# A fused gate/up/down block on eight cores: the first two gate tiles interleaved with the normalisation

## The chip, the cores and the metric

One Trainium2 chip, all eight cores, each running the same program on its own 1024 tokens (of 4 x 2048). The metric is device time in microseconds (us) of the slowest core. No core talks to another; each reads all the weights.

## The reference, cut to what matters

```python
xn = _layernorm(x, axis=-1)                       # x: (4, 2048, 4096) f32
attn = jnp.einsum('bsi,oi->bso', xn, weight) + bias        # weight (4096, 4096)
gate = jax.nn.silu(jnp.einsum('bsd,od->bso', xn, gate_w) * gate_s)   # gate_w (11008, 4096) int
up   = jnp.einsum('bsd,od->bso', xn, up_w) * up_s                    # up_w   (11008, 4096) int
ffn  = jnp.einsum('bsd,od->bso', gate * up, down_w) * down_s         # down_w (4096, 11008) int
return x + attn + ffn
```

## The kernel before

Tokens lie along the free axis and features along the partitions, so that the transposed activation `xnT` holds 32 k-tiles (KT = 32) of 128 features by 1024 tokens in bf16. The program has four stages, and in each the order of an engine's work is the order in which it is written; the engines meet through semaphores that are written out by hand.

**Statistics.** POOL's queue loads `xnT` in eight transfers of four k-tiles, VectorE (DVE) squares them into `hld`, and TensorE (PE) sums the values and the squares over the partitions with a column of ones, into `psA`. The mean and the reciprocal deviation are then spread to all partitions by matmuls with a row of ones, into `psB`, and VectorE copies them to `m_bc` and `r_bc`.

**Normalisation.** VectorE takes the 32 k-tiles in nine groups (XG = 2, 2, 4, 4, 4, 4, 4, 4, 4 k-tiles): a subtraction (L364, L379) into `hld`, a multiplication (L372, L384) back into `xnT`, and one increment of `s_xnv` for each group. Of the gate/up stage's work, TensorE can do in this time what needs only the groups that are ready.

**Gate and up.** 86 tiles (JT = 86) of 128 hidden features. For tile jt, PE runs 64 matmuls with the gate panel (L267, L269) into the lower half of a PSUM tensor, then 64 with the up panel (L276, L278) into its upper half. Even tiles use `psA`, odd tiles `psB`. Each matmul has 128x128 weights and streams 512 tokens, so that a k-tile takes two. The gate's last matmul increments `s_pg`, the up's last one `s_pu`. ScalarE (ACT) turns the gate half into `silu_t` (L435, after `s_pg`, and after the tile before has left `silu_t`, `s_hv`), VectorE multiplies it with the up half (L395, after `s_pu` and `s_si`), and each two tiles are stored to HBM in `hbf`. From tile 2 on PE waits for `s_si` and `s_hv` of tile jt - 2 before it writes the PSUM tensor anew. POOL's queue loads the panels, two deep (`gpan`, `upan`): gate panel jt waits for `s_pg` to reach jt - 1, up panel jt for `s_pu` to reach jt - 1, in this order in one queue. The panels of tiles 0 and 1 wait for nothing and are queued right behind the loads of `xnT`.

**Attention and down.** Eight passes of four output tiles: for each output tile 64 matmuls on `xnT` (L294, L296), then for each of the 86 hidden tiles eight matmuls on `hld` (L316, L318), two for each of the four PSUM slots, with `hld` and `dpan` read through rings from HBM.

In the gate of tile 0 every k-tile waits for its group before its two matmuls; the up of tile 0, the gate of tile 1 and the up of tile 1 follow:

```python
for kt in range(KT):
    if jt == 0:
        t.wait_ge(s_xnv, XGOF[kt])
```

Of the kernel before, what the change touches and what calls it, by code (L numbers as in the profile page):

```python
# [12 lines left out]
NTOK = 1024  # L13
D = 4096
DI = 11008
KT = 32
JT = 86
# [7 lines left out]
XG = [2, 2, 4, 4, 4, 4, 4, 4, 4]  # L25
XG0 = [0, 2, 4, 8, 12, 16, 20, 24, 28]
XGOF = []
# [11 lines left out]
def build_program():  # L39
# [17 lines left out]
    xnT = sb("xnT", [128, KT * NTOK], BF16)  # L57
# [4 lines left out]
    gpan = sb("gpan", [128, 2 * KT * 128], BF16)  # L62
    upan = sb("upan", [128, 2 * KT * 128], BF16)
# [13 lines left out]
    psA = ps("psA", [128, 2048])  # L77
    psB = ps("psB", [128, 2048])
# [4 lines left out]
    s_wgp = [sem("s_wg0"), sem("s_wg1")]  # L83
    s_wup = [sem("s_wu0"), sem("s_wu1")]
# [6 lines left out]
    s_pg = sem("s_pg"); s_pu = sem("s_pu"); s_pa = sem("s_pa")  # L91
    s_pdh = sem("s_pdh"); s_sq = sem("s_sq"); s_sq2 = sem("s_sq2")
    s_si = sem("s_si"); s_vc = sem("s_vc"); s_vst = sem("s_vst")
    s_st = sem("s_st"); s_hv = sem("s_hv"); s_ve = sem("s_ve")
    s_vch = sem("s_vch"); s_gch = sem("s_gch"); s_pde = sem("s_pde")
    s_xnv = sem("s_xnv"); s_xnp = sem("s_xnp"); s_mbc = sem("s_mbc"); s_wrm = sem("s_wrm")

    def rsem(sems, g):
        n = len(sems)
        return sems[g % n], 16 * (g // n + 1)  # L100
# [7 lines left out]
    with es, nc.Block() as blk:  # L108
        def pslot(dt):
            return [psA[:, 0:1024], psA[:, 1024:2048],  # L110
                    psB[:, 0:1024], psB[:, 1024:2048]][dt]
# [106 lines left out]
        def _(t):  # L218
            t.wait_ge(s_wrm, 1)
            for _ in range(24):  # L220
                t.matmul(psA[:, 0:512], hld[:, 8192:8320], hld[:, 8320:8832],
                         start=True, stop=True)
# [9 lines left out]
            for kt in range(KT):  # L232
# [3 lines left out]
                         start=(kt == 0), stop=(kt == KT - 1))  # L236
                t.matmul(psA[0:1, 512:1024], ones_col[:, :], xnT[:, o + 512:o + 1024],
                         start=(kt == 0), stop=(kt == KT - 1)).then_inc(s_px, 1)
                if kt >= 1:
# [4 lines left out]
                     start=True, stop=True).then_inc(s_pb, 1)  # L244
# [3 lines left out]
                     start=True, stop=True)  # L248
            t.matmul(psB[:, 512:1024], ones_row[0:1, :], srows[0:1, 512:1024],
                     start=True, stop=True).then_inc(s_pb, 1)  # L250
            t.wait_ge(s_st, 1)
            t.matmul(psB[:, 1024:1536], ones_row[0:1, :], srows[0:1, 2048:2560],
                     start=True, stop=True)
            t.matmul(psB[:, 1536:2048], ones_row[0:1, :], srows[0:1, 2560:3072],
                     start=True, stop=True).then_inc(s_pb, 1)
            for jt in range(JT):
                S = psA if jt % 2 == 0 else psB
                pan = (jt % 2) * KT * 128
                t.wait_ge(*rsem(s_wgp, jt))
                if jt >= 2:  # L260
                    t.wait_ge(s_si, jt - 1)
                    t.wait_ge(s_hv, jt - 1)
                for kt in range(KT):
                    if jt == 0:
                        t.wait_ge(s_xnv, XGOF[kt])
                    lhs = gpan[:, pan + kt * 128:pan + (kt + 1) * 128]
                    t.matmul(S[:, 0:512], lhs, xnT[:, kt * NTOK:kt * NTOK + 512],  # L267
                             start=(kt == 0), stop=(kt == KT - 1))
                    i2 = t.matmul(S[:, 512:1024], lhs,  # L269
                                  xnT[:, kt * NTOK + 512:kt * NTOK + 1024],  # L270
                                  start=(kt == 0), stop=(kt == KT - 1))
                i2.then_inc(s_pg, 1)
                t.wait_ge(*rsem(s_wup, jt))
                for kt in range(KT):
                    lhs = upan[:, pan + kt * 128:pan + (kt + 1) * 128]
                    t.matmul(S[:, 1024:1536], lhs, xnT[:, kt * NTOK:kt * NTOK + 512],  # L276
                             start=(kt == 0), stop=(kt == KT - 1))
                    i2 = t.matmul(S[:, 1536:2048], lhs,  # L278
                                  xnT[:, kt * NTOK + 512:kt * NTOK + 1024],
                                  start=(kt == 0), stop=(kt == KT - 1))  # L280
                i2.then_inc(s_pu, 1)
            t.wait_ge(s_si, JT)
            t.wait_ge(s_hv, JT)
            for p in range(NPASS):
                for dt in range(DTP):
                    i = p * DTP + dt
                    S = pslot(dt)
# [3 lines left out]
                    pan = (i % 2) * KT * 128  # L291
                    for kt in range(KT):
                        lhs = wch[:, pan + kt * 128:pan + (kt + 1) * 128]
                        t.matmul(S[:, 0:512], lhs, xnT[:, kt * NTOK:kt * NTOK + 512],  # L294
                                 start=(kt == 0), stop=False)
                        i2 = t.matmul(S[:, 512:1024], lhs,  # L296
                                      xnT[:, kt * NTOK + 512:kt * NTOK + 1024],
                                      start=(kt == 0), stop=False)
                    i2.then_inc(s_pa, 1)
                for jt in range(JT):  # L300
# [3 lines left out]
                    gi = p * HG + q2  # L304
# [7 lines left out]
                    for dt in range(DTP):  # L312
                        S = pslot(dt)
                        lhs = dpan[:, dsl + (j4 * DTP + dt) * 128:
                                   dsl + (j4 * DTP + dt + 1) * 128]
                        t.matmul(S[:, 0:512], lhs, hld[:, hsl:hsl + 512],  # L316
                                 start=False, stop=last)
                        i2 = t.matmul(S[:, 512:1024], lhs, hld[:, hsl + 512:hsl + 1024],  # L318
                                      start=False, stop=last)
# [186 lines left out]
```

## Time and profile before

| what | us |
|---|---|
| median of the two runs shown | 4468.75 (4139.83 and 4797.68) |
| profiled execution | 4138.11 |
| its span, slowest core (core 3) | 4136.6 |
| spans of the eight cores | 4125.2 to 4136.6 |
| TensorE busy in the span | 4067.7 (98%) |
| VectorE, ScalarE, POOL busy | 215.8, 100.6, 244.8 |

The span runs from the first to the last instruction of a core. Times in a timeline are microseconds from the start of that core's span. The duration printed beside a matmul is longer than the distance to the next one, because matmuls overlap in the engine: the distance between starts is what a matmul costs. The clock column gives the granted TensorE clock as a share of 2.4 GHz: 1.00 is 2.4 GHz and 0.50 is 1.2 GHz.

### The profile page before, as it was taken

To read this page: it belongs to the slowest core of one execution; us is meant where nothing else is said; L and a number is where in the kernel's file an instruction comes from. 1 tells how busy PE (TensorE), PEld (TensorE's weight loads), DVE (VectorE), ACT (ScalarE), POOL (GpSimd) and SP (SyncE) were. 2 spreads that over 40 slices of the span, in tenths; PEclk is the share of its full clock that TensorE was granted. 3 is DMA by queue.
4 is the path that set the end of the run, shared out by engine and by line. 5 is a ranking of instruction groups with operands and counts; after the bars stand their busy time and mean duration, and the time that the engine had idled before them with its cause. 6 is when DMAs were issued, how large, how long until landed. Compare 5 with 4: busy or idle time off the path is not lost.

```text
span 4136.6 us, 41064 instructions; the slowest of 8 cores (4125.2 to 4136.6 us)
## 1 busy us (share of the span) xinstructions
PE 4067.7 (98%) x18722; PEld 1832.7 (44%) x18722; DVE 215.8 (5%) x182; ACT 100.6 (2%) x90; POOL 244.8 (6%) x392
## 2 busy tenths in 40 slices
PE   6999999999999999999999999999999999999999
PEld 2444444444444444444444444444444444444444
DVE  5100000000000000000000000000000000000000
ACT  0000000000000000000000000000000000000000
POOL 0000000000000000000000000000000000000000
PEclk8999999999999999999999999999999999999999
DMA  7344444444444444444444447989898989798988
GB/s 122 71 87 86 88 85 88 79 91 83 90 83 91 83 85 82 92 82 92 82 92 82 84 79 159 228 184 230 181 232 176 231 182 228 183 228 185 227 185 217
DMA packets 239276, 551.62 MB, mean 133 GB/s; under 512 B 13570, under 2 KB 101634, under 8 KB 212994
## 3 DMA queue, kind: packets, MB, share of 16 engines
q0 software_dynamic: 124480, 312.50, 45.4%
q1 hardware_dynamic: 98322, 197.17, 15.4%
q10 hardware_dynamic: 16304, 39.33, 2.5%
q8 instruction: 150, 2.46, 0.2%
q14 instruction: 20, 0.16, 0.0%
HBM read 822.10 MB, written 39.32 MB: 208 GB/s over the span
## 4 chain that ended last, share of the span: by engine, by line
PE 94%; DMA 4%; DVE 1%; issue 0%; POOL 0%; DVEq 0%; SPq 0%; POOLq 0%
PE psA L276 7%; PE psB L278 7%; PE psB L269 7%; PE psA L278 7%; PE psB L276 7%; PE psB L267 7%; PE psA L269 7%; PE psA L267 7%; PE psA L316 6%; PE psA L318 6%; PE psB L318 6%; PE psB L316 6%; DMA hld<-hbf 3%; PE psA L294 3%; PE psB L294 3%; PE psB L296 3%
## 5 line engine op out<-in xcount | busy, mean ns | idle before, releaser
L267 PE MATMUL psA<-xnT,gpan 128*128 128x512 bf16 x1376 | 526.5, 383 | 18.4 <-DVE xnT L384 15.5
L316 PE MATMUL psA<-hld,dpan 128*128 128x512 bf16 x1376 | 521.5, 379 | 11.3 <-DMA hld<-hbf 11.3
L269 PE MATMUL psA<-xnT,gpan 128*128 128x512 bf16 x1376 | 526.8, 383 | 0.0
L276 PE MATMUL psA<-xnT,upan 128*128 128x512 bf16 x1376 | 521.7, 379 | 0.0
L278 PE MATMUL psA<-xnT,upan 128*128 128x512 bf16 x1376 | 521.5, 379 | 0.0
L267 PE MATMUL psB<-xnT,gpan 128*128 128x512 bf16 x1376 | 521.5, 379 | 0.0
L269 PE MATMUL psB<-xnT,gpan 128*128 128x512 bf16 x1376 | 521.5, 379 | 0.0
L276 PE MATMUL psB<-xnT,upan 128*128 128x512 bf16 x1376 | 521.5, 379 | 0.0
L278 PE MATMUL psB<-xnT,upan 128*128 128x512 bf16 x1376 | 521.5, 379 | 0.0
L316 PE MATMUL psB<-hld,dpan 128*128 128x512 bf16 x1376 | 521.5, 379 | 0.0
L318 PE MATMUL psB<-hld,dpan 128*128 128x512 bf16 x1376 | 521.5, 379 | 0.0
L318 PE MATMUL psA<-hld,dpan 128*128 128x512 bf16 x1376 | 521.5, 379 | 0.0
L267 PEld LDWEIGHTS psA<-xnT,gpan 128*128 128x128 bf16 x1376 | 135.2, 98 | 189.6 <-issue 29.8
L316 PEld LDWEIGHTS psA<-hld,dpan 128*128 128x128 bf16 x1376 | 134.6, 98 | 176.1 <-issue 14.5
L269 PEld LDWEIGHTS psA<-xnT,gpan 128*128 128x128 bf16 x1376 | 135.2, 98 | 163.9 <-issue 4.2
L276 PEld LDWEIGHTS psA<-xnT,upan 128*128 128x128 bf16 x1376 | 134.5, 98 | 162.9 <-issue 0.5
L267 PEld LDWEIGHTS psB<-xnT,gpan 128*128 128x128 bf16 x1376 | 134.8, 98 | 162.1
L276 PEld LDWEIGHTS psB<-xnT,upan 128*128 128x128 bf16 x1376 | 134.8, 98 | 162.1
L278 PEld LDWEIGHTS psB<-xnT,upan 128*128 128x128 bf16 x1376 | 134.8, 98 | 162.1
L269 PEld LDWEIGHTS psB<-xnT,gpan 128*128 128x128 bf16 x1376 | 134.8, 98 | 162.1
L278 PEld LDWEIGHTS psA<-xnT,upan 128*128 128x128 bf16 x1376 | 134.5, 98 | 162.7 <-issue 0.3
L316 PEld LDWEIGHTS psB<-hld,dpan 128*128 128x128 bf16 x1376 | 134.6, 98 | 162.4
(70 smaller groups left out, 1895.2 us busy)
## 6 DMA issues: line engine op xcount, KB each, us to landing
hld<-hbf SPq DMA_DIRECT2D x344, 512.0 KB, 6.2
gpan<-gp POOLq DMA_DIRECT2D x86, 1024.0 KB, 7.9
upan<-up POOLq DMA_DIRECT2D x86, 1024.0 KB, 10.1
dpan<-dw POOLq DMA_DIRECT2D x168, 512.0 KB, 8.4
wch<-wt POOLq DMA_DIRECT2D x32, 1024.0 KB, 12.1
hbf<-hsb ACTq DMA_DIRECT2D x43, 512.0 KB, 10.2
xt<-xf SPq DMA_DIRECT2D x32, 512.0 KB, 20.4
yt<-ost ACTq DMA_DIRECT2D x30, 512.0 KB, 8.1
```

What stands on the lines that cost most here:

```text
L267: t.matmul(S[:, 0:512], lhs, xnT[:, kt * NTOK:kt * NTOK + 512], start=(kt == 0), stop=(kt == KT - 1))
L269: i2 = t.matmul(S[:, 512:1024], lhs, xnT[:, kt * NTOK + 512:kt * NTOK + 1024], start=(kt == 0), stop=(kt == KT - 1))
L276: t.matmul(S[:, 1024:1536], lhs, xnT[:, kt * NTOK:kt * NTOK + 512], start=(kt == 0), stop=(kt == KT - 1))
L278: i2 = t.matmul(S[:, 1536:2048], lhs, xnT[:, kt * NTOK + 512:kt * NTOK + 1024], start=(kt == 0), stop=(kt == KT - 1))
L294: t.matmul(S[:, 0:512], lhs, xnT[:, kt * NTOK:kt * NTOK + 512], start=(kt == 0), stop=False)
L296: i2 = t.matmul(S[:, 512:1024], lhs, xnT[:, kt * NTOK + 512:kt * NTOK + 1024], start=(kt == 0), stop=False)
L316: t.matmul(S[:, 0:512], lhs, hld[:, hsl:hsl + 512], start=False, stop=last)
L318: i2 = t.matmul(S[:, 512:1024], lhs, hld[:, hsl + 512:hsl + 1024], start=False, stop=last)
```

## The change

The gates of tiles 0 and 1 are computed together. For each of the nine groups of k-tiles PE waits once for `s_xnv` and then runs, for each k-tile, two matmuls of tile 0 into `psA` and two of tile 1 into `psB`. Before the first group it now waits for both gate panels. Both increments of `s_pg` come from the last matmuls of the last group. Then the up of tile 0 and the up of tile 1 follow, and from tile 2 on the loop is as before. Nothing is changed on the other engines or in the queues.

```diff
--- before.py
+++ after.py
@@ -253,16 +253,43 @@
                      start=True, stop=True)
             t.matmul(psB[:, 1536:2048], ones_row[0:1, :], srows[0:1, 2560:3072],
                      start=True, stop=True).then_inc(s_pb, 1)
-            for jt in range(JT):
+            t.wait_ge(*rsem(s_wgp, 0))
+            t.wait_ge(*rsem(s_wgp, 1))
+            lastg = [None, None]
+            for gi, (k0g, klg) in enumerate(zip(XG0, XG)):
+                t.wait_ge(s_xnv, gi + 1)
+                for kt in range(k0g, k0g + klg):
+                    for jt in (0, 1):
+                        S = psA if jt == 0 else psB
+                        pan = (jt % 2) * KT * 128
+                        lhs = gpan[:, pan + kt * 128:pan + (kt + 1) * 128]
+                        t.matmul(S[:, 0:512], lhs, xnT[:, kt * NTOK:kt * NTOK + 512],
+                                 start=(kt == 0), stop=(kt == KT - 1))
+                        lastg[jt] = t.matmul(
+                            S[:, 512:1024], lhs,
+                            xnT[:, kt * NTOK + 512:kt * NTOK + 1024],
+                            start=(kt == 0), stop=(kt == KT - 1))
+            lastg[0].then_inc(s_pg, 1)
+            lastg[1].then_inc(s_pg, 1)
+            for jt in (0, 1):
+                S = psA if jt == 0 else psB
+                pan = (jt % 2) * KT * 128
+                t.wait_ge(*rsem(s_wup, jt))
+                for kt in range(KT):
+                    lhs = upan[:, pan + kt * 128:pan + (kt + 1) * 128]
+                    t.matmul(S[:, 1024:1536], lhs, xnT[:, kt * NTOK:kt * NTOK + 512],
+                             start=(kt == 0), stop=(kt == KT - 1))
+                    i2 = t.matmul(S[:, 1536:2048], lhs,
+                                  xnT[:, kt * NTOK + 512:kt * NTOK + 1024],
+                                  start=(kt == 0), stop=(kt == KT - 1))
+                i2.then_inc(s_pu, 1)
+            for jt in range(2, JT):
                 S = psA if jt % 2 == 0 else psB
                 pan = (jt % 2) * KT * 128
                 t.wait_ge(*rsem(s_wgp, jt))
-                if jt >= 2:
-                    t.wait_ge(s_si, jt - 1)
-                    t.wait_ge(s_hv, jt - 1)
+                t.wait_ge(s_si, jt - 1)
+                t.wait_ge(s_hv, jt - 1)
                 for kt in range(KT):
-                    if jt == 0:
-                        t.wait_ge(s_xnv, XGOF[kt])
                     lhs = gpan[:, pan + kt * 128:pan + (kt + 1) * 128]
                     t.matmul(S[:, 0:512], lhs, xnT[:, kt * NTOK:kt * NTOK + 512],
                              start=(kt == 0), stop=(kt == KT - 1))
```

## Rows read from the trace of the kernel before

**Rows 1.** The page: busy time of the engines; shares of the chain that ended last.
```profile
PE 4067.7 (98%) x18722; PEld 1832.7 (44%) x18722; DVE 215.8 (5%) x182; ACT 100.6 (2%) x90; POOL 244.8 (6%) x392
...
PE 94%; DMA 4%; DVE 1%; issue 0%; POOL 0%; DVEq 0%; SPq 0%; POOLq 0%
```

**Rows 2.** PE's waits, core 3: waiter <- releaser: us in total, times, longest us.
```profile
PE psA L267 <- DVE xnT L384: 15.5, 8, 2.9
PE psA L316 <- DMA hld<-hbf: 11.3, 7, 2.6
```

**Rows 3.** Timeline of DVE, core 3: start us, length us, engine, line, instruction.
```profile
78.18 1.22 DVE L372 TENSOR_TENSOR xnT<-hld,r_bc 128x2048 bf16<-128x2048 bf16 x1 [0.17 <-DVE r_bc L369]
...
84.56 2.29 DVE L384 TENSOR_TENSOR xnT<-hld,r_bc 128x4096 bf16<-128x4096 bf16 x1
...
113.31 2.29 DVE L384 TENSOR_TENSOR xnT<-hld,r_bc 128x4096 bf16<-128x4096 bf16 x1
```

**Rows 4.** Timeline of PE, core 3, from the first gate group to tile 1.
```profile
79.55 0.59 PE L267 MATMUL psA<-xnT,gpan 128*128 128x512 bf16 x1 [2.87 <-DVE xnT L372]
...
115.75 0.41 PE L267 MATMUL psA<-xnT,gpan 128*128 128x512 bf16 x1 [2.90 <-DVE xnT L384]
...
118.94 0.60 PE L276 MATMUL psA<-xnT,upan 128*128 128x512 bf16 x1
...
119.59 0.38 PE L276 MATMUL psA<-xnT,upan 128*128 128x512 bf16 x1
...
132.97 0.38 PE L267 MATMUL psB<-xnT,gpan 128*128 128x512 bf16 x1
```

**Rows 5.** Busy time by stretch, core 3: PE, PEld, DVE, ACT, POOL, clock, DMA share, GB/s.
```profile
12.00:35.00 23.00, 16.50 (x59) 5.49 (x60) 9.98 (x16) 0.00 (x0) 2.23 (x3) 0.85 1.08 161
...
79.40:96.50 17.10, 10.88 (x24) 2.91 (x24) 16.21 (x9) 0.00 (x0) 0.00 (x0) 0.53 0.08 16
96.50:102.20 5.70, 2.71 (x12) 1.13 (x13) 5.45 (x3) 0.00 (x0) 0.00 (x0) 1.00 0.01 3
102.20:109.10 6.90, 4.81 (x12) 1.42 (x11) 6.59 (x4) 0.00 (x0) 0.00 (x0) 0.51 0.00 0
...
115.90:119.40 3.50, 3.50 (x10) 1.24 (x9) 0.00 (x0) 0.17 (x1) 0.00 (x0) 0.51 0.00 0
```

**Rows 6.** Timeline of POOL: two panel loads of core 3, then one of core 6.
```profile
37.87 0.56 POOL L160 DMA_DIRECT2D gpan<-gp  x1
...
133.68 0.53 POOL L166 DMA_DIRECT2D upan<-up  x1 [13.46 <-PE psA L278]
...
37.29 0.56 POOL L160 DMA_DIRECT2D gpan<-gp  x1
```

**Rows 7.** DMA issues, gate panel 1, cores 3 and 6: KB each, us to landing.
```profile
gpan<-gp POOLq DMA_DIRECT2D x1, 1024.0 KB, 39.1
...
gpan<-gp POOLq DMA_DIRECT2D x1, 1024.0 KB, 38.5
```

**Rows 8.** Timeline of PE, core 6: the first gate matmul.
```profile
76.11 0.58 PE L267 MATMUL psA<-xnT,gpan 128*128 128x512 bf16 x1 [2.87 <-DVE xnT L372]
```

**Rows 9.** Timeline of ACT and of DVE, core 3: tile 0 leaves psA.
```profile
120.53 1.11 ACT L435 ACTIVATE silu_t<-psA,sgc 128x1024 f32<-128x1024 f32 x1
...
133.32 1.28 DVE L395 SCALAR_TENSOR_TENSOR hsb<-psA,susdc,silu_t 128x1024 bf16<-128x1024 f32 x1 [17.72 <-PE psA L278]
```

**Rows 10.** Timeline of PE in the down stage, core 3, then its busy time by stretch.
```profile
2600.38 0.38 PE L318 MATMUL psB<-hld,dpan 128*128 128x512 bf16 x1
2600.59 0.38 PE L316 MATMUL psA<-hld,dpan 128*128 128x512 bf16 x1
...
3000.00:3050.00 50.00, 50.00 (x234) 22.67 (x232) 0.00 (x0) 0.00 (x0) 5.18 (x7) 1.00 1.04 231
```

**Rows 11.** Spans and granted clocks of the cores: the shortest and the longest.
```profile
core 2: 4125.2 us, clock 0.994
core 3: 4136.6 us, clock 0.994
```

## The prediction

> **What bounds the kernel now.** I read the page first: TensorE is busy for 98% of the span and holds 94% of the chain that ended last [rows 1]. So only what takes matmuls off PE's path, or fills time in which PE stands still, can move the end. I looked next at PE's waits, to see where it stands still. Two entries matter here: in the gate of tile 0 PE waits 15.5 us in eight pieces for the normalised k-tiles, and in the down stage 11.3 us in seven pieces for `hld` [rows 2]. The change is about the first.
>
> Then the timelines around it. VectorE's multiplications of four k-tiles start at 84.56 and, six groups later, at 113.31: a group each 28.75 / 6 = 4.79 us, and the last one ends at 115.60 [rows 3]. PE starts its first group at 79.55 and its last at 115.75, 0.15 us behind VectorE [rows 4]. In between it has 8 matmuls for each 4.79 us, and they fill only part of it. From 115.75 on nothing on VectorE's side holds PE: it runs the 8 matmuls of the last group, starts the up of tile 0 at 118.94 and the gate of tile 1 at 132.97 [rows 4]. The pace there is that of the whole rest of the kernel: 62 matmuls from 119.59 to 132.97, which is 215.8 ns each [rows 4], so a half tile of 64 takes 13.81 us.
>
> Last the granted clock by stretch, because a matmul costs twice as much at the lower level. The stage before and around the gate of tile 0 changes level again and again: 0.53 from 79.4 to 96.5 with PE busy for 10.88 of 17.10 us, 1.00 to 102.2, 0.51 to 109.1, and 0.51 again from 115.9 to 119.4 with PE busy throughout, after which it stays at the upper level [rows 5]. At 1.2 GHz a matmul of 512 columns takes 0.427 us here (the last group: about 3.2 us for its 8, of which the first still ran at the upper level [rows 4]; in stretches wholly at the lower level the starts stand 0.427 apart, as 512 columns at 1.2 GHz).
>
> **The change part by part.** *The 64 gate matmuls of tile 1* move from 132.97 to 146.78 into the time of the normalisation. Behind the last group, PE's work up to the end of tile 1 was 8 + 64 + 64 + 64 = 200 matmuls; it becomes 16 + 64 + 64 = 144. At the upper level throughout, the last group ends at 115.75 + 16 x 0.2158 = 119.20, the two ups take 128 x 0.2158 = 27.62, and tile 1 ends at 146.82. Before, it ends at 132.97 + 128 x 0.2158 = 160.59. The difference is 13.8 us. Note that it is 64 matmuls, not 56: the 8 that are added behind the last group are paid for by the clock, since before that group ran at 1.2 GHz on this core.
>
> *Does the first part fit under the normalisation?* A group of four k-tiles has now 16 matmuls, 3.45 us at the upper level against 4.79 us between groups, 6.83 us at the lower one. So at the lower level PE falls behind VectorE and works without a gap, and at the upper level it catches up by 1.34 us a group. In all, 112 matmuls stand ahead of the last group, 24.2 us at the upper level, and 36.2 us lie between 79.55 and 115.75 [rows 4]. The 12.0 us that are over pay for 12.0 / 0.211 = 57 matmuls at the lower level, if they come early. The clock is at the lower level when the first group starts [rows 5]. How soon does it rise? With PE busy without a gap it rose after 3.5 us (115.9 to 119.4), with PE busy for 4.81 of 6.90 us it rose after 6.9 us, and with 10.88 of 17.10 after 17.1 us [rows 5]. In the new order PE is busy without a gap from 79.55, but for a short stop between the groups, so I take a rise within 3.5 to 7 us, 8 to 16 matmuls at the lower level against the 57 that are free. I cost it at nothing.
>
> *Does it fall again?* The stretches at the upper level ended after PE had been busy for 2.71 of 5.70 us, 48% [rows 5]. In the statistics stage, with bursts of 16 matmuls and a wait for the next transfer, PE was busy for 16.50 of 23.00 us at a mean clock of 0.85 [rows 5], so it fell there too, for short parts. In the new order a group at the upper level is 3.45 of 4.79 us, 72%, with stops of 1.3 us where the old order had stops of 2.9 us [rows 2]. I take it that the clock stays up, and keep as the other end the last group wholly at the lower level: 6.83 us in place of 3.45, a cost of 3.4 us.
>
> *The waits.* 32 waits for `s_xnv` become 9. What PE gains by it is nothing, since the matmuls come behind VectorE either way. The last k-tile of a group becomes ready with its first in both orders. *The new wait for gate panel 1* stands ahead of everything PE does from there. The panel is issued at 37.87 and takes 39.1 us to land, at 77.0, while the first group starts at 79.55 [rows 4, 6, 7]. On core 6, which has the least room, it lands at 37.29 + 38.5 = 75.8 and PE starts at 76.11 [rows 6 to 8]. So it lies just under the normalisation, with 0.3 to 2.6 us to spare. If it is late by 1 or 2 us, the first group is late by as much and the spare 12.0 us take it up. I cost it at nothing; from about 8 us of lateness (12.0 less the 3.4 for 16 slow matmuls) it would cost one for one.
>
> *The increments.* `s_pg` reaches 1 at 119.2, where it reached 1 at 118.9: ACT's first activation, at 120.53 to 121.64 [rows 9], and the load of gate panel 2 behind it shift by 0.3 us. Gate panel 2 is wanted at 146.8. `s_pg` is at 2 already then, so that POOL's queue issues up panel 2 at 133.7, as before [rows 6], and gate panel 3 right behind it. They are wanted at 160.6 and at 174.4, so that even the 39.1 us that a panel took behind four others [rows 7] would hold gate panel 3 to within the time, and up panel 2 stands ahead of it in the queue. VectorE takes tile 0 out of `psA` at 133.3 to 134.6 [rows 9]; ACT's activation of tile 1 now waits for that (one `silu_t`), where before it waited for the gate of tile 1. It is done at about 135.9, and its reader, VectorE, needs the up of tile 1, at 146.8. Tile 2 writes `psA` from 146.8. Nothing there is late.
>
> *Switching between psA and psB* at each second matmul. The down stage does this already: L318 into `psB` at 2600.38, L316 into `psA` at 2600.59, the usual pace, and a clock of 1.00 over 50 us in which PE is busy throughout [rows 10]. So its cost is nothing. The Trainium skill, "TensorE: Matmul & The Clock Gate", in the section on a second failure mode by psum-queue depth-cycling, speaks against the change: with 512 columns and a cycling through PSUM banks PE stops for moments between groups and the clock goes up and down. [...]
>
> *What comes after* shifts to an earlier time as a whole. Every tile from 2 to 85 and every pass has PE as its bound, and the eight cores all shift by about the same.
>
> **The sum.** 4138.1 - 13.8 = 4124.3 us. It is made against the profiled execution. Of the two runs shown the faster, 4139.83, agrees with that within 2 us; the median, 4468.75, lies halfway to a run of 4797.68 that no row of this trace explains, and is not what I forecast against. The gain is 0.33%; about 2% is what a measurement of this kernel can tell from no change, so I expect "no change" in that sense.
>
> **The rivals.**
> *The last groups at 1.2 GHz.* The 1.3 us stops bring the clock down and the last group is caught in it. For it: the clock did fall in this stage with PE partly busy. Against: the share busy is 72% where 48% was the case. Tile 1 ends at 150.2: 4138.1 - 10.4 = 4127.7.
> *Given back later.* The earlier start meets a later wait, that for `hld` in the down stage: 11.3 us in all on this core [rows 2]. If it grew by 60% it would take 7 of the 13.8 us: 4131. Against: the order and distance of loads and matmuls there are the same, only earlier.
> *Gate panel 1 too late.* It takes 8 us of lateness to cost anything, and the margin is positive on all cores as read. A lateness of 10 to 16 us would cost 1.4 to 7.4 us more than the spare 8.6: 4126 to 4132.
> *Slower: the clock stays at 1.2 GHz for the whole of the doubled gate.* Then PE, not VectorE, sets its end: 79.55 + 128 x 0.427 = 134.2, and tile 1 ends at 161.8, 1.2 us later than before: 4139.3. It decides against the change from about 122 of the 128 matmuls at the lower level on. For it: 17 us at that level at the start of this stage [rows 5]. Against: PE was idle for a third of those 17 us and would now be busy throughout. [...]
> A change of more than 2% (83 us) would need something in the remaining 4000 us, of which I see nothing.
>
> **How the numbers follow.** Chances: forecast 0.70; last groups at the lower level 0.13; given back later 0.07; panel late 0.02; slower by the clock 0.06; over 2% either way 0.02. All but the last lie within 2% of the time before: faster 0.01, same 0.98, slower 0.01. The predicted time is the forecast's, 4124.3. For the range, the cores' spans in one execution go from 4125.2 to 4136.6 [rows 11] with equal clocks, and the slowest core is not always the same; I allow 10 us of that below the forecast, 4114, and above it the range reaches past the slower rival to 4141.
>
> **What would show it.** Right: in the new trace the gate matmuls into `psA` and `psB` alternate in the normalisation, the clock is 1.00 from about 88 us on, PE's waits for L384 fall from 15.5 to about 8 to 9 us (six or seven stops of 1.3 us), the first up starts about 3.5 us behind the last group, and tile 1 ends about 31.1 us behind that group's start, where it was 44.8. Wrong: 6.8 us from the last group to the up (clock), a wait for `gpan` ahead of the first gate matmul that is longer than 8 us, a new wait of PE in tiles 2 and 3 (panels, `silu_t`), or more than 11.3 us for `hld`.

## The result

| what | before | after |
|---|---|---|
| profiled execution, us | 4138.11 | 4124.21 |
| its span, slowest core, us | 4136.6 (core 3) | 4122.7 (core 1) |
| spans of the cores, us | 4125.2 to 4136.6 | 4116.4 to 4122.7 |
| all executions, median, us | 4151.01 (29) | 4147.82 (30) |

The ratio of after to before is 0.9963, with a 95% interval of 0.9945 to 0.9981: 0.37% faster, with 1 outside the interval, and far inside the 2% of the prediction's "no change". The medians in the last row are not to be compared: a part of the executions of either kernel had a lower clock on one half of the chip, up to 4932.68 us, and the ratio leaves these out.

The page of the changed kernel: PE is busy for 5.9 us less in a span that is 13.9 us shorter, and the rest of the difference is standing time [rows 1].

```profile
PE 4061.8 (99%) x18722; PEld 1831.9 (44%) x18722; DVE 215.9 (5%) x182; ACT 100.6 (2%) x90; POOL 244.8 (6%) x392
...
PE 94%; DMA 4%; DVE 1%; issue 0%; POOL 0%; DVEq 0%; SPq 0%; POOLq 0%
```

PE's waits on core 1 (waiter <- releaser: us in total, times, longest us). The wait for the normalisation (L411 is the old L384) is half of what it was, 8.0 for 15.5, in stops of 1.2 us for 2.9; the wait for `hld` is 11.9 where it was 11.3 [rows 2].

```profile
PE psA L343 <- DMA hld<-hbf: 11.9, 7, 3.7
PE psA L266 <- DVE xnT L411: 8.0, 7, 1.2
```

The timeline of PE on core 1, from the last group to tile 2 (L266, L268: the two gates; L280, L282: the two ups; L294: the gate from tile 2 on). It answers to [rows 4].

```profile
113.19 0.38 PE L266 MATMUL psA<-xnT,gpan 128*128 128x512 bf16 x1 [1.18 <-DVE xnT L411]
113.41 0.38 PE L268 MATMUL psA<-xnT,gpan 128*128 128x512 bf16 x1
113.62 0.38 PE L266 MATMUL psB<-xnT,gpan 128*128 128x512 bf16 x1
...
116.64 0.38 PE L280 MATMUL psA<-xnT,upan 128*128 128x512 bf16 x1
...
144.27 0.38 PE L294 MATMUL psA<-xnT,gpan 128*128 128x512 bf16 x1
```

16 matmuls from 113.19 to 116.64 are 3.45 us, and tile 2 starts 31.08 us after the last group. Before, these were 115.75 and 160.60: 44.85 us. The difference is 13.77 us. It is the same on all eight cores after (31.08); before, cores 0, 1, 3 and 7 have 44.85 and cores 2, 4, 5 and 6 have 43.16, which is the clock of the last group. The kernel before, tile 2 on core 3, then the last group and tile 2 on core 6:

```profile
160.60 0.38 PE L267 MATMUL psA<-xnT,gpan 128*128 128x512 bf16 x1
...
112.31 0.38 PE L267 MATMUL psA<-xnT,gpan 128*128 128x512 bf16 x1 [1.33 <-DVE xnT L384]
...
155.47 0.38 PE L267 MATMUL psA<-xnT,gpan 128*128 128x512 bf16 x1
```

The busy time by stretch on core 1 (PE, PEld, DVE, ACT, POOL, clock, DMA share, GB/s), which answers to [rows 5]:

```profile
76.90:83.20 6.30, 6.21 (x16) 2.17 (x16) 5.94 (x4) 0.00 (x0) 0.00 (x0) 0.52 0.60 105
83.20:113.20 30.00, 22.02 (x99) 8.99 (x98) 28.60 (x13) 0.00 (x0) 0.00 (x0) 1.00 0.00 1
113.20:116.70 3.50, 3.50 (x17) 1.61 (x18) 0.00 (x0) 0.24 (x1) 0.00 (x0) 1.00 0.02 5
```

PE starts at the lower level, works without a gap, and after about 6 us the clock is at 2.4 GHz and stays there. On the eight cores this takes 2.7 to 5.9 us from the first gate matmul.

### The profile page after: what moved, and what is told of

It reads as the page before. It is cut to its first block, busy times and chain, and to the rows that moved or that the text cites. A ratio compares the mean times of both kernels' runs of the same rounds, so it can differ in the third digit from the quotient of the medians.

```text
span 4122.7 us, 41041 instructions; the slowest of 8 cores (4116.4 to 4122.7 us)
## 1 busy us (share of the span) xinstructions
PE 4061.8 (99%) x18722; PEld 1831.9 (44%) x18722; DVE 215.9 (5%) x182; ACT 100.6 (2%) x90; POOL 244.8 (6%) x392
## 4 chain that ended last, share of the span: by engine, by line
PE 94%; DMA 4%; DVE 1%; issue 0%; POOL 0%; DVEq 0%; SPq 0%; POOLq 0%
PE psB L305 7%; PE psB L294 7%; PE psA L303 7%; PE psB L303 7%; PE psA L294 7%; PE psB L296 7%; PE psA L305 7%; PE psA L296 7%; PE psA L343 6%; PE psA L345 6%; PE psB L343 6%; PE psB L345 6%; DMA hld<-hbf 3%; PE psA L321 3%; PE psA L323 3%; PE psB L323 3%
## 5 line engine op out<-in xcount | busy, mean ns | idle before, releaser
L343 PE MATMUL psA<-hld,dpan 128*128 128x512 bf16 x1376 | 521.9, 379 | 11.9 <-DMA hld<-hbf 11.9
L294 PE MATMUL psA<-xnT,gpan 128*128 128x512 bf16 x1344 | 509.4, 379 | 0.0
L296 PE MATMUL psA<-xnT,gpan 128*128 128x512 bf16 x1344 | 509.4, 379 | 0.0
L303 PE MATMUL psA<-xnT,upan 128*128 128x512 bf16 x1344 | 509.4, 379 | 0.0
L305 PE MATMUL psA<-xnT,upan 128*128 128x512 bf16 x1344 | 509.4, 379 | 0.0
L294 PE MATMUL psB<-xnT,gpan 128*128 128x512 bf16 x1344 | 509.4, 379 | 0.0
L296 PE MATMUL psB<-xnT,gpan 128*128 128x512 bf16 x1344 | 509.4, 379 | 0.0
L303 PE MATMUL psB<-xnT,upan 128*128 128x512 bf16 x1344 | 509.4, 379 | 0.0
L305 PE MATMUL psB<-xnT,upan 128*128 128x512 bf16 x1344 | 509.4, 379 | 0.0
L343 PEld LDWEIGHTS psA<-hld,dpan 128*128 128x128 bf16 x1376 | 134.7, 98 | 177.0 <-issue 15.7
L345 PEld LDWEIGHTS psB<-hld,dpan 128*128 128x128 bf16 x1376 | 134.8, 98 | 162.7 <-issue 0.5
L343 PEld LDWEIGHTS psB<-hld,dpan 128*128 128x128 bf16 x1376 | 134.7, 98 | 162.6 <-issue 0.5
L345 PEld LDWEIGHTS psA<-hld,dpan 128*128 128x128 bf16 x1376 | 134.7, 98 | 161.7 <-issue 0.3
L294 PEld LDWEIGHTS psB<-xnT,gpan 128*128 128x128 bf16 x1344 | 131.7, 98 | 158.4
L294 PEld LDWEIGHTS psA<-xnT,gpan 128*128 128x128 bf16 x1344 | 131.7, 98 | 158.4
```

Source lines behind the costliest of these rows:

```text
L296: i2 = t.matmul(S[:, 512:1024], lhs, xnT[:, kt * NTOK + 512:kt * NTOK + 1024], start=(kt == 0), stop=(kt == KT - 1))
L305: i2 = t.matmul(S[:, 1536:2048], lhs, xnT[:, kt * NTOK + 512:kt * NTOK + 1024], start=(kt == 0), stop=(kt == KT - 1))
L343: t.matmul(S[:, 0:512], lhs, hld[:, hsl:hsl + 512], start=False, stop=last)
```

## The experiments

Two lengths are used below, since they can be read to 0.1 us in one trace, where the whole execution varies by several: from the first matmul of the last group to the first of tile 2 (before 43.16 or 44.85, after 31.08), and the time of the profiled core from there to the end.

The kernels of the runs write the two matmuls of one k-tile as a helper, `pair(panel, tensor, tile, offset, kt)`, and the cuts are written as if the kernel that they are held against did so too; a comment behind `#` is an explanation for the reader. The half dose and the late panel are held against the changed kernel, the other runs against the kernel before.

**Half of the work moved.** Of the gate of tile 1 only 16 k-tiles are interleaved.

```diff
                 for kt in range(k0g, k0g + klg):
-                    for jt in (0, 1):                  # both gates
+                    i0 = pair(gpan, psA, 0, 0, kt)     # gate of tile 0
+                    if kt < 16:
+                        pair(gpan, psB, 1, 0, kt)      # gate of tile 1
...
+            for kt in range(16, KT):                   # after the up of tile 0
+                i1 = pair(gpan, psB, 1, 0, kt)
```

> Only the first 16 of the 32 k-tiles of tile 1's gate (32 of its 64 matmuls) are interleaved with the normalisation; the other 32 run after the up of tile 0. Measure: time from the first matmul of the last group to the first matmul of tile 2. Before it is 44.8 us on core 3 (200 matmuls of 0.2158 us, and the last group of 8 partly at 1.2 GHz: 1.7 us more), after the change it is 31.1 (144 matmuls). Theory (each matmul moved is worth its own 0.216 us, the clock is worth at most 1.7): 168 matmuls, 36.3 us, up to 38.0 where the last group meets 1.2 GHz again, since the later groups hold only 8 matmuls for 4.8 us. In all 5 to 7 us under the kernel before. Rival (the gain is mostly that the clock is kept up through the stage): no gain left here, 43 to 45 us, because the groups that decide, the last ones, are as thin as before.

Measured: 4127.17 us, 11.65 under the 4138.82 of the kernel before beside it, one execution each. From the last group to tile 2: 36.25, 36.26 and 36.26 us on three cores, 37.7 to 37.9 on four and 38.50 on core 4. The shortest is 168 matmuls at 0.2158 to the hundredth, so each matmul that is moved is worth its own length: 6.9 us for 32 of them, from 43.16 us. The rival, with 43 to 45, is out. The clock fell again as soon as the groups were thin, as core 4's stretches show:

```profile
84.00:98.00 14.00, 9.82 (x45) 4.20 (x46) 13.38 (x7) 0.00 (x0) 0.00 (x0) 1.00 0.00 1
...
99.00:105.00 6.00, 1.92 (x10) 0.75 (x10) 5.69 (x4) 0.00 (x0) 0.00 (x0) 1.00 0.00 0
105.00:108.50 3.50, 3.11 (x8) 0.88 (x8) 3.40 (x2) 0.00 (x0) 0.00 (x0) 0.57 0.00 0
...
114.50:118.00 3.50, 3.43 (x9) 1.23 (x10) 0.00 (x0) 0.00 (x0) 0.00 (x0) 0.50 0.00 0
```

The last group and the first matmuls of the up run at 0.50 there; this is the 2.2 us by which core 4 is longer than the shortest, more than the 1.7 that I had allowed. The 11.65 us of the whole execution are more than the 5 to 7 expected. No trace was kept of the execution beside it; against the kept one of the kernel before (core 3, 4136.6 us) the slowest core here, core 1, is 11.0 us shorter: its last group starts 2.0 us earlier, the stage takes 7.2 us less, and what follows 1.8 us less. So only the 7.2 are the stage's, and one execution doesn't resolve the rest.

**The clock alone.** PE is kept as busy as after the change, with throwaway matmuls, and nothing is moved.

```diff
+            def extra(kt):                             # overwritten later
+                lhs = gpan[:, KT * 128 + kt * 128:KT * 128 + (kt + 1) * 128]
+                for h in (0, 512):
+                    t.matmul(psB[:, h:h + 512], lhs,
+                             xnT[:, kt * NTOK + h:kt * NTOK + h + 512],
+                             start=True, stop=True)
...
+                    i0 = pair(gpan, psA, 0, 0, kt)
+                    if gi < len(XG) - 1:
+                        extra(kt)
```

> The order of before, but in every group except the last, PE also runs tile 1's gate matmuls as throwaway work (the results are overwritten; the gate of tile 1 is computed in full after the up of tile 0). So PE is as busy in the normalisation as after the change, and nothing is moved out of the later path. Theory: the clock stays at 2.4 GHz from the first groups on, on all cores, and the last group of 8 takes 1.7 us in place of up to 3.4: 43.2 us from the last group's first matmul to tile 2 on every core, where the kernel before has 43.2 to 44.9; the time is 0 to 2 us under before. Rival (density itself is what helps): close to 31 us and 12 us or more under before. Rival (denser work does not hold the clock): the granted clock in the stage goes up and down as before.

Measured: 43.16 or 43.17 us on all eight cores, where the kernel before has 44.85 on half of them. Core 5, by stretch and in the timeline of the last group:

```profile
86.60:116.60 30.00, 21.68 (x96) 8.96 (x96) 28.69 (x13) 0.00 (x0) 0.00 (x0) 1.00 0.00 1
```

```profile
116.68 0.38 PE L261 MATMUL psA<-xnT,gpan 128*128 128x512 bf16 x1 [1.18 <-DVE xnT L418]
...
118.40 0.38 PE L261 MATMUL psA<-xnT,upan 128*128 128x512 bf16 x1
```

1.72 us for the last group of 8, at 1.00 from 86.6 on. So the clock's own share of the 13.8 us is 1.7 us on the cores that had been caught at 1.2 GHz and nothing on the others. The whole execution took 4143.11 us, 4.3 over the 4138.82 beside it, where 0 to 2 under was expected: the gain in the stage is 1.7 at most. Core 5, the slowest, had its first k-tiles ready only at 80.3, and from tile 2 to the end it takes 3981.7 us, 5.7 more than core 3 before, where nothing is changed. A single execution can't show 1.7 us.

**The switching of PSUM alone.** The order of before up to the last group; then the up of tile 0 and the gate of tile 1 alternate.

```diff
             for kt in range(KT):
                 i2 = pair(upan, psA, 0, 1024, kt)
+                i1 = pair(gpan, psB, 1, 0, kt)
```

> The gate of tile 0 alone with the normalisation, as before; after it, the up of tile 0 (into psA) and the gate of tile 1 (into psB) alternate at each second matmul, 128 matmuls with 128/2 switches of the PSUM tensor outside of any wait. Theory (a switch costs nothing): 215.8 ns from start to start, 27.6 us for the 128, clock 1.00, and 43.2 to 44.9 us from the last group to tile 2, the time of before. Rival (cycling through PSUM banks makes PE stop for moments and brings the clock down): more than 216 ns a matmul, up to 427 ns, that is up to 27 us more.

Measured: 43.16 us on five cores, 44.85 on two and 45.40 on one, whose clock was at the lower level for the whole last group and for the first matmuls behind it; 4134.06 us, 4.8 under the 4138.82 beside it, which one execution doesn't resolve. The timeline of core 7 across a switch:

```profile
125.27 0.38 PE L263 MATMUL psA<-xnT,upan 128*128 128x512 bf16 x1
125.48 0.38 PE L261 MATMUL psB<-xnT,gpan 128*128 128x512 bf16 x1
125.70 0.38 PE L263 MATMUL psB<-xnT,gpan 128*128 128x512 bf16 x1
125.91 0.38 PE L261 MATMUL psA<-xnT,upan 128*128 128x512 bf16 x1
```

The starts are 0.21 to 0.22 us apart across each switch, as within a tensor. On five cores the whole length of 43.16 us is 200 matmuls at the usual 0.2158. The rival is out: the switching costs nothing that can be read.

**Another half tile.** The up of tile 0 in place of the gate of tile 1.

```diff
+            t.wait_ge(*rsem(s_wup, 0))
...
+                    i0 = pair(gpan, psA, 0, 0, kt)
+                    i1 = pair(upan, psA, 0, 1024, kt)
```

> In place of the gate of tile 1, the up of tile 0 is interleaved with the gate of tile 0, so that both results go into psA; the gate and the up of tile 1 follow. It waits for up panel 0, which lands 6 us before gate panel 1. Theory (what counts is 64 matmuls out of the later path, whichever they are): 31.1 us from the last group to tile 2 and 12 to 14 us under before, as with the change. Rival (the choice of tile matters, by the load of gate panel 2, by silu_t, or by the wait for gate panel 1): 1 us or more away from the change's 31.1, with a new wait of PE in tile 2.

Measured: 31.07 or 31.08 us on all cores, and 4126.08 us against 4138.82, 12.7 under. No new wait in PE's list. Which half tile is taken does not matter.

**The change again, as a control for the next three.**

> The changed kernel itself, as the control for the three beside it on the same chip. 67.3 us from the first gate matmul to the first matmul of tile 2 (before: 81.0), 13.8 us under the kernel before, a ratio of 0.9967.

Measured: ratio to before 0.9959, interval 0.9933 to 0.9985, on another chip than the four runs above; 67.28 us from the first gate matmul to tile 2. From the end of VectorE's first multiplication, when the first k-tiles are ready, it is 67.4 us on all eight cores. This second length is used below, since on two cores of each run the first matmul's record is missing.

**Three half tiles.**

```diff
+            t.wait_ge(*rsem(s_wup, 0))
...
+                    ia = pair(gpan, psA, 0, 0, kt)
+                    ib = pair(gpan, psB, 1, 0, kt)
+                    ic = pair(upan, psA, 0, 1024, kt)
```

> Three half tiles are interleaved with the normalisation: the gates of tiles 0 and 1 and the up of tile 0; the up of tile 1 follows. 24 matmuls to a group of four k-tiles are 5.2 us at 2.4 GHz against 4.8 us between groups, so PE, not VectorE, becomes the bound of the stage and hardly stops. Theory: from the first gate matmul to tile 2 it takes 256 matmuls of 0.2158 us and about 3.4 us for some 16 of them at 1.2 GHz, 58.7 us, where the change takes 67.3: 8.6 us less than the change, 22 us less than before, a ratio of 0.9946 to before. Rival (the earlier end of tile 1 meets the loads of the panels of tile 2, which are only released by tile 0 and now come closer together): PE waits up to 8 us ahead of tile 2 or of its up, and the gain over the change is near nothing.

Measured: ratio to before 0.9938, interval 0.9912 to 0.9965, against 0.9946 expected. In the profiled execution the spans are 4102.4 to 4109.3 us, where the control's are 4112.4 to 4121.4. From the first k-tiles to tile 2: 57.7 to 58.3 us on the eight cores, 9.1 to 9.8 less than with two gates. The interval overlaps with the control's, so the gain over the change is shown by the stage's length on each core, not by the ratio. PE on core 4, its start, and the beginning of tile 2:

```profile
77.00:85.00 8.00, 7.87 (x25) 3.05 (x25) 7.58 (x5) 0.00 (x0) 0.00 (x0) 0.65 0.35 62
85.00:134.80 49.80, 49.54 (x227) 22.59 (x231) 27.95 (x13) 3.51 (x3) 1.59 (x3) 1.00 0.25 37
```

```profile
134.63 0.38 PE L263 MATMUL psB<-xnT,upan 128*128 128x512 bf16 x1
134.85 0.38 PE L290 MATMUL psA<-xnT,gpan 128*128 128x512 bf16 x1
```

PE is busy for 57.4 of the 57.8 us. The rival's wait ahead of tile 2 is not there: on core 4 POOL issues gate panel 2 at 120.88 and it lands 9.6 us later, 4.4 us before PE wants it, and no core stops there. POOL's timeline, then the DMA issues of that moment (KB each, us to landing):

```profile
120.88 0.53 POOL L160 DMA_DIRECT2D gpan<-gp  x1 [81.09 <-PE psB L263]
```

```profile
gpan<-gp POOLq DMA_DIRECT2D x1, 1024.0 KB, 9.6
```

**Four half tiles.**

```diff
+            t.wait_ge(*rsem(s_wup, 0))
+            t.wait_ge(*rsem(s_wup, 1))
...
+                    ic = pair(upan, psA, 0, 1024, kt)
+                    ie = pair(upan, psB, 1, 1024, kt)
```

> All four half tiles of tiles 0 and 1 are interleaved with the normalisation. PE works as much without a stop as with three, and its last matmul of tile 1 ends 58.7 us after the first, but now all panels and both PSUM tensors come free only at that end: gate panel 2 is issued 0.5 us later and takes 7.9 us to land, and the activation and product of tile 0 (1.3, 1.1 and 1.3 us) run only then. Theory: PE stops for about 8.4 us ahead of tile 2, 67 us from the first gate matmul to tile 2, no better than the change. Rival (the panel is there in time): 58.7 us as with three, or 63 us if only the activation is waited for.

Measured: 4128.03 us. PE's waits on core 3; the load of gate panel 2 in POOL's timeline; PE's timeline at tile 2; and the busy time of the stretch behind it:

```profile
PE psA L289 <- DMA gpan<-gp: 10.0, 1, 10.0
...
PE psA L261 <- DMA upan<-up: 6.9, 1, 6.9
```

```profile
139.22 0.53 POOL L160 DMA_DIRECT2D gpan<-gp  x1 [100.48 <-PE psB L263]
```

```profile
149.99 0.58 PE L289 MATMUL psA<-xnT,gpan 128*128 128x512 bf16 x1 [10.02 <-DMA gpan<-gp]
```

```profile
150.00:153.00 3.00, 3.00 (x8) 1.05 (x9) 0.00 (x0) 0.00 (x0) 0.00 (x0) 0.50 0.97 146
```

The wait ahead of tile 2 is there, as expected: 7.3 to 10.0 us on the eight cores, where I had 8.4, with a load that took 7.7 to 10.4 us to land. From the first gate matmul to tile 2 it is 64.2 to 68.0 us on the six cores on which that is recorded, where I had 67. But the theory said nothing of two terms that the change does not have. The wait for up panel 1 ahead of the first group holds PE on core 3 until 82.05, 4.2 us after the first k-tiles are ready (77.87), and after the stop tile 2 starts at 1.2 GHz and takes 29.2 to 30.4 us on the cores in place of 27.6. So tile 2 starts 72.1 us after the first k-tiles on core 3, and from the first k-tiles to tile 3 it takes 98.2 to 103.8 us on the cores, where the change takes 95.1 and three half tiles 85.3 to 86.0: four half tiles are 3 to 9 us behind the change.

**Gate panel 1 late.** Two attention panels, which are needed only much later, are queued ahead of it.

```diff
             panel_load(0)
-            panel_load(1)
+            wch_load(0, 0)
+            wch_load(0, 1)
+            half_load(gpan, gp, s_wgp, 1)
+            half_load(upan, up, s_wup, 1)
             for jt in range(2, JT - 2):
                 panel_load(jt)
-            wch_load(0, 0)
-            wch_load(0, 1)
```

> The changed kernel, with two loads that are needed only much later (the first two attention panels, moved to here from the end of the gate stage) queued ahead of gate panel 1, so that it lands about 11 us later, near 88 us, 9 to 12 us after the first k-tiles are ready. Theory (12.0 us are to spare, less 3.4 for the slow first matmuls, so from 8.6 us of lateness on it costs one for one): the last group starts 1 to 3 us behind VectorE, and tile 2 starts 32 to 34 us after VectorE's last multiplication, where the change has 31.2. Rival (the wait ahead of the first group costs in full): 40 us or more. Rival (the two loads' own traffic disturbs nothing and the panel is early enough): 31.2.

Measured: the first gate matmul starts at 87.9 to 89.1 us. From the end of VectorE's last multiplication to tile 2 the change takes 31.2 us. Here it is 32.1 to 34.2 us on seven cores, and 31.2 on core 7, whose first k-tiles were ready only 10.1 us before PE's start. Core 3, first PE and then VectorE:

```profile
88.43 0.59 PE L274 MATMUL psA<-xnT,gpan 128*128 128x512 bf16 x1 [14.23 <-DMA gpan<-gp]
...
146.12 0.38 PE L302 MATMUL psA<-xnT,gpan 128*128 128x512 bf16 x1
```

```profile
110.84 2.29 DVE L419 TENSOR_TENSOR xnT<-hld,r_bc 128x4096 bf16<-128x4096 bf16 x1
```

PE is 11.4 us late at the first group (ready at 76.9) and 1.8 us late at tile 2 (33.0 for 31.2). So 9.6 of the 11.4 us were taken up by the stage, where I had worked out 8.6; on the five late cores on which the first matmul is recorded it is 9.4 to 10.5 us. The spare time is real and about 1 to 2 us larger than was worked out, and the slow first matmuls are the term that was too large: I had 16 of them, 3.4 us, where the clock stayed at the lower level for 5.0 us on core 3 and 3.1 us on core 0. At 0.427 for 0.2158 us that is 12 and 7 matmuls, 2.5 and 1.5 us more, and 12.0 less these is 9.5 and 10.5.

## Why the prediction was right

The sum was 13.8 us and the profiled executions differ by 13.90. It is worth seeing how much of that agreement is earned. From core 3 before to core 1 after: the last group's first matmul is 2.56 us earlier (115.75, 113.19), which is the statistics stage and nothing of the change; from there to tile 2 it is 13.77 us less, which is the change; and from tile 2 to the end it is 3978.4 us where it was 3976.0, 2.4 more. The first and the third happen to cancel. A fairer statement is the 13.77, and the ratio with its interval, 0.19% to 0.55%, in which the 0.33% lies.

*The removal from the path.* Of the 64 moved matmuls 8 now stand in the last group, so 56 leave the stretch behind its start: 56 x 0.2158 is 12.1 us, which is what the four cores lost whose last group had run at 2.4 GHz before. With half of them moved such a core took 36.26 for 43.16, 32 matmuls less. Shown.

*The clock.* I had written that the gain was 64 matmuls rather than 56 because the last group ran at 1.2 GHz on this core. That is right for core 3 and for three others, and too much by 1.7 us for the rest: on cores 2, 4, 5 and 6 the stage went from 43.16 to 31.08, 12.1 us. The run with the clock alone and the run with half of the work moved show the two terms by themselves. The forecast that the clock would rise soon and stay was right on all eight cores: it rose between 79.1 and 85.4 us, in the control too, where 88 was named. Two of the prediction's readings of core 3 before were incomplete. The stretch at the lower level that it counts as 17.10 us had begun at 68.2, before the stage. And of a second stretch at the upper level, 109.1 to 116.0, it gives no busy time; it was 2.54 us.

The Trainium skill, "TensorE: Matmul & The Clock Gate", says in its section on a second failure mode by psum-queue depth-cycling that in a kernel at bf16 and 512 columns, cycling through PSUM banks, the clock went up and down. The traces here do not show that: in the run with the switching alone the starts stay 0.21 to 0.22 us apart, and in the change the clock stays at 1.00.

*The waits.* PE's stops for VectorE fell to 8.0 us on core 1 and to 8.0 to 9.6 on the eight cores; 8 to 9 were forecast. Gate panel 1 was there in time on all cores, and the run with the late panel bears out a spare time of 9.4 to 10.5 us, where 8.6 had been worked out. The 39.1 us that the prediction says a panel took behind four others were behind six loads not yet landed, four of `xnT` and two panels; nothing hung on it.

*Given back later*: from the first matmul of tile 3 to the end, the median of the eight cores is 3945.0 us before and 3946.0 after, and 3942.8 to 3945.4 in the experiments, with 5 to 16 us between the cores of one execution. Nothing is given back that can be told from this spread. By its letter one of the prediction's signs of being wrong did come, more than 11.3 us for `hld`: it is 11.9 on core 1. But that was read off one core. The eight cores wait 4.4 to 11.3 us for `hld` before (8.0 on average) and 7.2 to 11.9 after (8.8), and core 3, the slowest before, fell from 11.3 to 7.4. The sign could not tell the kernels apart, and the rival wanted 7 us more.

*The slower rival* fell by the clock's rows: on core 1 only 14 of the 128 gate matmuls ran at the lower level, where it needed 122.

What the prediction missed was a neighbour, not a step of its own: the 12.0 us that it counted as spare were enough for a good part of another half tile, 9.1 to 9.8 of its 13.8 us.

## What to carry to other kernels

Where, as here, the bound engine waits in small pieces for another engine's chain, count the pieces and fill them with its own later work that needs the same input; each instruction moved is worth its own length, up to the point at which the bound engine no longer waits. Beyond that point nothing is gained in the stage, and the work that is moved must still leave the buffers of the next step free early enough: three half tiles gained 9 us more, and four lost that and 3 to 9 us besides, to two panel loads and the clock. Check the panel's landing time against the first use, and read the effect in the stage of each core, since the whole execution varies by more than the effect.

## What the runs showed of the hardware

With PE at 22.02 of 30.00 us (core 1) and stops of 1.2 us between groups the clock stayed at 2.4 GHz on all eight cores; with 8 matmuls for each 4.8 us, in the same stage, it went up and down between its two levels (before, and in the half-dose run after 105 us). In the half-dose run the clock of core 4 was at the lower level into the up, and there core 4 paid 2.2 us and not the 1.7 of the last group.

In the run with four half tiles each core's stop of 7.3 to 10.0 us was followed by a stretch at 0.50 at the beginning of tile 2, which made that tile 1.6 to 2.8 us longer, so there the stop cost more than its own length.

The load of a gate panel took 7.9 us to land in the kernel before (the median), and 39.1 on core 3 when it was issued as six earlier loads were still to land. Other loads issued right behind it are not shown to slow it: gate panel 2 took 7.7 to 10.4 us on the cores with four half tiles, where three loads follow within 2 us, 7.6 to 10.3 with three, and 7.7 to 9.5 in the change, where none follows for 14 us.
